# Both masked layers with 512-column products, drained by ScalarE and VectorE in pairs of banks

**Profiler page.** How to read it: one execution, slowest core, us unless ns; L and a number is a source line. 1 busy time by engine, 2 the same in 40 slices (tenths; PEclk the granted TensorE clock), 3 DMA queues, 4 the chain that set the end, 5 groups by cost and what they waited for, 6 DMA issues and landing times.

```text
span 730.8 us, 11138 instructions
## 1 busy us (share of the span) xinstructions
PE 722.3 (99%) x4299; PEld 642.6 (88%) x4299; DVE 536.4 (73%) x613; ACT 403.9 (55%) x512; POOL 112.7 (15%) x213
## 2 busy tenths in 40 slices
PE   8899999999999999999999999999999999999998
PEld 6788888888999999888888888888889999988886
DVE  4899789967898997993866888591289799658022
ACT  4665546445688996645344554433359799553210
POOL 4003111131111111141340050000001112001010
PEclk9999999999999999999999999999999999999999
DMA  8887999498489879789997699935537997755532
GB/s 302 291 325 226 370 335 413 154 372 312 166 290 355 299 242 352 271 288 406 409 406 236 231 282 401 386 112 198 199 119 261 319 328 268 267 216 173 192 135 105
DMA packets 62103, 201.11 MB, mean 275 GB/s; under 512 B 8210, under 2 KB 15122, under 8 KB 62050
## 3 DMA queue, kind: packets, MB, share of 16 engines
q1 hardware_dynamic: 42882, 131.35, 50.6%
q0 software_dynamic: 18592, 68.51, 25.9%
q10 hardware_dynamic: 576, 0.52, 0.2%
HBM read 153.70 MB, written 46.66 MB: 274 GB/s over the span
## 4 chain that ended last, share of the span: by engine, by line
PE 93%; DMA 4%; DVE 1%; SPq 1%; issue 0%; ACT 0%; POOL 0%
PE bank_pair L1313 17%; PE bank_pair L1251 15%; PE bank_pair L1234 13%; PE bank_pair L1233 13%; PE bank_pair L1235 13%; PE bank_pair L1320 8%; PE bank_pair L1265 8%; PE bank_pair L1344 3%; DMA w_lo_f<-w_dram 3%; PE bank_pair L1351 2%; DMA val<-x_dram 1%; DVE w_lo L882 0%; DVE act_f L1009 0%; SPq L391 0%; DVE lora_h L1051 0%
## 5 line engine op out<-in xcount | busy, mean ns | idle before, releaser
L882 DVE TENSOR_TENSOR w_lo<-w_lo_f,w_hi 128x1024 fp32r<-128x1024 f32 x146 | 177.7, 1219 | 44.6 <-ACT w_hi L607 44.6
L607 ACT ACTIVATE w_hi<-w_lo_f 128x1024 fp32r<-128x1024 f32 (+1 forms) x150 | 155.5, 1041 | 90.7 <-PE bank_pair L1265 30.4
L1233 PE MATMUL bank_pair<-act,w_hi 128*128 128x512 f32 x448 | 174.8, 390 | 0.0
L1234 PE MATMUL bank_pair<-act,w_hi 128*128 128x512 f32 x448 | 174.8, 390 | 0.0
L1235 PE MATMUL bank_pair<-act,w_lo 128*128 128x512 f32 x448 | 174.3, 389 | 0.0
L1251 PE MATMUL bank_pair<-act,w_hi 128*128 128x512 f32 x512 | 131.2, 398 | 2.8 <-ACT w_hi L607 2.4
L1313 PE MATMUL bank_pair<-act,w_hi 128*128 128x256 f32 x1024 | 133.3, 283 | 0.0
L1313 PEld LDWEIGHTS bank_pair<-act,w_hi 128*128 128x128 f32 x1024 | 127.5, 192 | 0.0
L604 ACT ACTIVATE val<-bank_pair,bias 128x512 f32<-128x512 f32 x96 | 64.1, 681 | 87.2 <-PE bank_pair L1235 78.4
L1251 PEld LDWEIGHTS bank_pair<-act,w_hi 128*128 128x128 f32 x512 | 93.3, 192 | 20.7 <-ACT w_hi L607 3.3
L929 DVE SCALAR_TENSOR_TENSOR w_lo_f<-w_lo_f,coeff_sb,aux 128x1024 f32<-128x1024 f32 x64 | 81.9, 1279 | 30.2 <-ACT w_lo_f L636 28.3
(11 more groups left out here) (54 smaller groups left out, 538.9 us busy)
## 6 DMA issues: line engine op xcount, KB each, us to landing
w_lo_f<-w_dram SPq DMA_DIRECT2D x90, 512.0 KB, 6.1
w_lo_f<-mask_dram SPq DMA_DIRECT2D x64, 512.0 KB, 4.2
kept_hi<-w_hi POOLq DMA_DIRECT2D x28, 512.0 KB, 6.3
kept_lo<-w_lo POOLq DMA_DIRECT2D x28, 512.0 KB, 7.7
aux<-w_dram POOLq DMA_DIRECT2D x32, 448.0 KB, 5.0
w_lo<-kept_lo SPq DMA_DIRECT2D x28, 512.0 KB, 3.7
w_hi<-kept_hi SPq DMA_DIRECT2D x28, 512.0 KB, 4.6
kept_b<-lora_b POOLq DMA_DIRECT2D x32, 256.0 KB, 9.6
```

Source lines behind the costliest of these rows:

```text
L607: return nc.scalar.activation(dst, src, ACT.Copy, scale=scale)
L882: tt(lo_slot(u), src, hi_slot(u).bitcast(F32), ALU.subtract).then_inc(split_ready, 1)
L1233: nc.tensor.matmul(dst, lhs_hi, moving_hi, start=start, stop=False, skip_group_check=more)
L1234: nc.tensor.matmul(dst, lhs_hi, moving_lo, start=False, stop=False, skip_group_check=more)
```

**Starting point.**

| what | value |
|---|---|
| time, median of 3 runs | 732.46 us (731.81 to 735.02) |
| the profiled execution: its own time | 732.59 us |
| its span in the trace | 730.8 us, 11138 instructions |
| TensorE products (PE) busy | 722.3 us (99%) |
| VectorE (DVE) busy | 536.4 us (73%) |
| ScalarE (ACT) busy | 403.9 us (55%) |
| GpSimd (POOL) busy | 112.7 us (15%) |
| mean granted TensorE clock | 0.998 |
| L1313, high weights of layer 2, 256 columns | x1024, 133.3 us busy |
| L1320, low weights of layer 2, 256 columns | x512, 71.9 us busy |
| L1251, high weights of layer 0, 512 columns | x512, 131.2 us busy |
| L1265, low weights of layer 0, 256 columns | x512, 72.9 us busy |
| L604, ScalarE reads a bank and adds the bias | x96, mean 681 ns |
| L1031, VectorE adds a bank to `val` | x64, mean 684 ns |
| L882, VectorE makes a low weight | x146, mean 1219 ns |
| L929, VectorE merges a masked weight | x64, mean 1279 ns |

**Reference program.**

```python
x = x + einsum('bsi,boi->bso', x, weight0[ids0])          # layer 0: one weight per batch
x = x + einsum('bti,oi->bto', x, W1) + b1 + low-rank term  # layer 1: shared weight
sign = (2 * mask - 1)                                      # layer 2: masked
x = x + einsum('bsi,oi->bso', x, W2) + b2 + einsum('bsi,bio->bso', x, sign) * coeff[:, None, None]
x = x + einsum('bsd,od->bso', x, W3) + b3 + low-rank term  # layer 3: shared weight
```

**Change tried.** In layer 2 of both groups, a high weight is multiplied once with the 512 columns of `both_parts` in place of twice with 256. A unit then fills a bank and a tile a pair of banks, of which the kernel has four, so a tile's banks are wanted again after 4 tiles (8 before). The drain of a tile takes two steps: ScalarE adds the bias to the left halves of the two banks and writes `val`, then VectorE adds the right halves to `val` (`drain_low`), as it does in layer 0. The split of the result (`result_hi`, `result_lo`) moves to the end of the iteration, behind the second weight. The waits for free banks at the start of layer 2 and of layer 3 follow the new places of the tiles. Layer 0 keeps its banks and its work.

```diff
--- before.py
+++ after.py
@@ -35,6 +35,8 @@
 COPIES = 4
 FIRST_UNIT = (0, OWN, OWN + PRODUCTS, 2 * OWN + PRODUCTS)
 LORA_SCALE = {1: 2.0, 3: 1.0}
+
+WIDE_GROUPS = (0, 1)
 
 FIRST_UNITS = [(0, 0), (1, 0), (2, 0), (0, 1), (1, 1), (2, 1)]
 
@@ -237,6 +239,7 @@
         summed_weights = sem("summed_weights")
         weight_step = sem("weight_step")
         own_drained = sem("own_drained")
+        masked_begun = sem("masked_begun")
         own_hi = sem("own_hi")
         own_split = sem("own_split")
         x_hi = sem("x_hi")
@@ -329,12 +332,16 @@
 
             return (banks[0:4], banks[4:8]) if layer == 1 else (banks[4:8], banks[0:4])
 
-        def own_bank(t):
-            return banks[(t + 4) % 8]
-
-        def own_pair(t, h):
-
-            return bank_pairs[t % 4][:, :].rearrange("p (b h n) -> p b h n", b=PAIR, h=2)[:, :, h, :]
+        def pair_at(layer, t):
+
+            return (t + layer) % 4
+
+        def own_bank(layer, t, b):
+            return banks[2 * pair_at(layer, t) + b]
+
+        def own_pair(layer, t, h):
+
+            return bank_pairs[pair_at(layer, t)][:, :].rearrange("p (b h n) -> p b h n", b=PAIR, h=2)[:, :, h, :]
 
         @block.sync
         def _(sp):
@@ -645,8 +652,8 @@
             def masked_drain(g, t):
                 j, o = 1 - t // OT, t % OT
                 act_e.wait_ge(units_done, unit(g, 2, 2 * t + 1) + 1)
-                identity(val_tile(o, j), own_bank(t)[:, :],
-                         bias[:, OT + o:OT + o + 1]).then_inc(own_drained, 1)
+                identity(by_batch(val_tile(o, j)), own_pair(2, t, 0), bias[:, OT + o:OT + o + 1]).then_inc(
+                    masked_begun if g in WIDE_GROUPS else own_drained, 1)
 
             def result_hi(g, layer, t):
                 j, o = 1 - t // OT, t % OT
@@ -737,10 +744,11 @@
                             merged_weight(g, i)
                         if i == 2 * t + HI - 1 and t and layer == 2:
                             masked_drain(g, t - 1)
-                            result_hi(g, layer, t - 1)
+                            if g not in WIDE_GROUPS:
+                                result_hi(g, layer, t - 1)
                         if layer == 2 and i + AHEAD < OWN:
                             sign(g, i + AHEAD)
-                    if layer == 0 and t:
+                    if t and (layer == 0 or g in WIDE_GROUPS):
                         result_hi(g, layer, t - 1)
                     if layer == 0 and g == 0:
                         for o in range(OT):
@@ -941,12 +949,17 @@
                 dve.wait_ge(units_done, unit(g, 0, last_unit(g, 0, t)) + 1)
                 if g:
                     dve.wait_ge(val_loaded[t], 16)
-                tt(by_batch(val_tile(o, j)), own_pair(t, 0), by_batch(val_tile(o, j)), ALU.add).then_inc(half_drained, 1)
-
-            def drain_low(g, t):
+                tt(by_batch(val_tile(o, j)), own_pair(0, t, 0), by_batch(val_tile(o, j)), ALU.add).then_inc(half_drained, 1)
+
+            def drain_low(g, layer, t):
                 j, o = 1 - t // OT, t % OT
-                dve.wait_ge(half_drained, TILES * g + t + 1)
-                tt(by_batch(val_tile(o, j)), own_pair(t, 1), by_batch(val_tile(o, j)), ALU.add).then_inc(own_drained, 1)
+                if layer == 0:
+                    dve.wait_ge(half_drained, TILES * g + t + 1)
+                else:
+
+                    dve.wait_ge(masked_begun, TILES * WIDE_GROUPS.index(g) + t + 1)
+                tt(by_batch(val_tile(o, j)), own_pair(layer, t, 1), by_batch(val_tile(o, j)), ALU.add).then_inc(
+                    own_drained, 1)
 
             def result_lo(g, layer, t):
                 j, o = 1 - t // OT, t % OT
@@ -1074,11 +1087,11 @@
                         if layer == 2 and i + AHEAD < OWN:
                             merge(g, i + AHEAD)
                         if i == 2 * t + HI - 1 and t:
-                            if layer == 0:
-                                drain_low(g, t - 1)
+                            if layer == 0 or g in WIDE_GROUPS:
+                                drain_low(g, layer, t - 1)
                             else:
                                 result_lo(g, layer, t - 1)
-                    if layer == 0 and t:
+                    if t and (layer == 0 or g in WIDE_GROUPS):
                         result_lo(g, layer, t - 1)
                     if layer == 0 and g == 0:
                         for o in range(OT):
@@ -1097,7 +1110,9 @@
                                 lora_b_part(g, l)
                 if layer == 0:
                     drain(g, TILES - 1)
-                    drain_low(g, TILES - 1)
+                    drain_low(g, layer, TILES - 1)
+                elif g in WIDE_GROUPS:
+                    drain_low(g, layer, TILES - 1)
                 result_lo(g, layer, TILES - 1)
 
             def next_weights(g, layer, i):
@@ -1282,16 +1297,13 @@
                 for i in range(OWN):
                     t, b = own_at(g, layer, i)
                     j, o = 1 - t // OT, t % OT
-                    ring = 8 if layer else 4
-                    if b == 0 and t >= ring:
-                        pe.wait_ge(own_drained, own_tiles(g, layer) + t - ring + 1)
-                    elif b == 0 and layer:
-
-                        pe.wait_ge(sum_done, sum_at(g, 1, (1, 2) if t < 4 else (2, 1), t % 4))
-                    elif b == 0 and g:
-
+                    if b == 0 and t >= 4:
+                        pe.wait_ge(own_drained, own_tiles(g, layer) + t - 4 + 1)
+                    elif b == 0 and (g or layer):
+
+                        before = (g, 1) if layer else (g - 1, 3)
                         for m in (0, 1):
-                            pe.wait_ge(sum_done, sum_at(g - 1, 3, (1, 2) if t < 2 else (2, 1), 2 * (t % 2) + m))
+                            pe.wait_ge(sum_done, sum_at(*before, (1, 2) if t < 2 else (2, 1), 2 * (t % 2) + m))
                     u = unit(g, layer, i)
                     if layer == 0:
                         for ks in halves if u < IN_PARTS else (halves[0] + halves[1],):
@@ -1308,16 +1320,20 @@
                             c = (k // HT + 1, j + 1)
                             pe.wait_ge(c_split, 4 * HT * g + HT * FINISHED.index(c) + M_AT[k % HT] + 1)
                         s = SLOTS[g, layer][k // HT + 1, j + 1]
+                        col = (k - o) % KT
+                        w = hi_slot(u)[:, col * P:(col + 1) * P]
+                        if g in WIDE_GROUPS:
+                            nc.tensor.matmul(own_bank(layer, t, b)[:, :], w, both_parts(s, k % HT, b),
+                                             start=n == 0, stop=False)
+                            continue
                         for h in range(2):
-                            col = (k - o) % KT
-                            nc.tensor.matmul(own_bank(t)[:, b * TOKENS:(b + 1) * TOKENS],
-                                             hi_slot(u)[:, col * P:(col + 1) * P], part(s, k % HT, h)[:, b, :],
+                            nc.tensor.matmul(own_bank(layer, t, b)[:, 0:TOKENS], w, part(s, k % HT, h)[:, b, :],
                                              start=n == h == 0, stop=False)
                     pe.wait_ge(split_ready, split_units(g, layer, i))
                     for n, k in enumerate(ks):
                         s = SLOTS[g, layer][k // HT + 1, j + 1]
                         col = (k - o) % KT
-                        last = nc.tensor.matmul(own_bank(t)[:, b * TOKENS:(b + 1) * TOKENS],
+                        last = nc.tensor.matmul(own_bank(layer, t, b)[:, 0:TOKENS],
                                                 lo_slot(u)[:, col * P:(col + 1) * P], part(s, k % HT, 0)[:, b, :],
                                                 start=False, stop=n == KT - 1)
                     last.then_inc(units_done, 1)
@@ -1366,7 +1382,7 @@
 
                 def bank_free(n):
 
-                    pe.wait_ge(own_drained, drained + (TILES - 4 + n // 2 if layer == 1 else OT + n) + 1)
+                    pe.wait_ge(own_drained, drained + TILES - 4 + n // 2 + 1)
 
                 for m in range(HT):
                     bank_free(m)
```

**Effect.** About level: a run takes 0.39% more time than it did.

The changed kernel takes 736.57 us, the median of 22 runs (730.85 to 740.6), against 732.93 us before (22 runs, 730.92 to 736.52). The ratio is 1.0039, with a 95% interval of 1.0024 to 1.0054: 0.4% slower. The profiled execution took 737.28 us, its span is 735.5 us. What follows about stages comes from one profiled execution of each kernel.

What follows compares the result with a forecast made beforehand. TensorE was taken to set layer 2's pace until VectorE's lead ran out, then VectorE at 5.9 us per tile. Gains of 1.5 us in the first group and 0 in the second gave 732.5 - 1.5 = 731.0 us, range 727.0 to 736.5.

Steps and rivals of the forecast that it cites:

- TensorE's saving: Layer 2, both groups: the wide product saves 0.087 us per unit, 5.6 us over 64 units, if nothing else holds TensorE up.
- VectorE's pace: Layer 2: one added operation, some 0.60 us back to back, takes VectorE's round per tile from 5.27 to about 5.9 us.
- The way to 739 us: Layer 2: new ScalarE-VectorE handshakes open gaps, VectorE's round becomes 6.2 us per tile, 739 us; chance of slower 0.17.
- What the layers 2 gain: First group's layer 2 gains half, about 1.5 us; the second group's gains 0 of 2.8 us.
- the prediction's working of the lead in the second layer 2: Second group: counting back from the last low weights, 632.3 against 639.2 us, VectorE's lead was about 1 us near unit 11.
- the sum, 732.5 - 1.5 = 731.0 us: Whole kernel: only the first group's layer 2 gain of about 1.5 us is taken off 732.5 us.
- bank waits and the later splits: Claimed to lie behind three tiles of slack and cost nothing.

**Why the prediction was wrong.**

The prediction was 731.0 us, 1.5 us less than before, with a range of 727.0 to 736.5 us; the kernel takes 736.57 us, 0.4% more than before. The direction was wrong, and the time lies just outside the range.

**The main cause.** The change gives VectorE one more operation per tile of layer 2, 0.68 us long, on an engine that was nearly full. Its round for a tile grows from 5.27 to 5.86 us, more than the 5.59 us that TensorE now needs. Once its lead is used up, VectorE sets the pace of layer 2, and it enters the next layer late, where TensorE waits for it. With that operation taken out and all else of the change kept, the kernel took 728.45 us, 0.7% less than before, and both layers 2 took 89.39 us (92.16 before, 91.59 and 93.33 with the change). With the operation halved in width and all its waits kept, they took 89.49 and 90.00 us. So in layer 2 it is the length of this operation, and not the banks, the later splits or the handshake. In the first layer 3 the length is not all of it. VectorE enters that layer 2.19 us behind TensorE before and 5.88 us with the change; without the operation it is 3.37 us and with half of it 5.34 us, 0.70 us of which is a wait of the handshake at the last tile.

**TensorE's saving: right.** The wide product was to save 0.087 us per unit, 5.6 us in all. Without VectorE's operation each of the two layers 2 is 2.77 us shorter, 5.5 us together. The Trainium skill ("TensorE: Matmul & The Clock Gate", section "Back-to-back issue gap") gives N / 2.4 + 2.5 ns as the gap of an isolated warm product; by that, one of 512 columns in place of two of 256 would save 2.5 ns, an estimate of 1.3 us over the 512. The trace has 1.84 us for eight wide ones and 1.92 us for sixteen narrow ones, 10 ns saved for each wide one, and decides.

**VectorE's pace: right.** The prediction had 5.9 us per tile and no new gaps in the round; the trace has 5.86. The way to 739 us that it named, a round of 6.2 us because of gaps in the handshakes, didn't happen.

**What the layers 2 gain: too high by 2.1 us.** The prediction gave the first layer 2 half of its saving, 1.5 us, and the second nothing. The first gained 0.6 us and the second lost 1.2 us. How it would come about was right. TensorE starts a unit every 2.79 us as long as VectorE has a lead, that is, has the low weights ready before TensorE wants them. The lead lasts for 24 of the 32 units in the first layer 2. In the second it lasts for 11; there VectorE stands 4.6 us for a late mask, which uses it up. From there on a unit takes 2.93 us, half of VectorE's 5.86 us per tile and more than the old 2.88. What the round of the prediction didn't hold is one more operation, the split of the next layer's low-rank weights (L1049), which VectorE makes once in each layer 2. Before, it cost nothing; with the lead gone, the unit behind it takes 3.54 us in the first layer 2 and 3.55 in the second (timelines of VectorE and TensorE, kernel after):

```profile
261.71 0.69 DVE L1049 TENSOR_TENSOR lora_a<-lora_a_raw,lora_a 128x512 fp32r<-128x512 f32 x1
...
263.59 1.22 PE L1336 MATMUL bank_pair<-act,w_lo 128*128 128x256 f32 x8 [0.41 <-DVE w_lo L890]
```

There is also a slip in the prediction's working of the lead in the second layer 2: 639.2 - 632.3 = 6.9 us at the end, less ten tiles of 0.49 us, leaves 2.0 us at unit 11 and not about 1; the trace before has 2.1 us at the unit after it. Its conclusion, that the lead is gone from there on, holds all the same.

**The step that failed: the sum, 732.5 - 1.5 = 731.0 us, has no term for what comes behind layer 2.** The prediction had VectorE fall back 0.3 us per tile, but it closed the sum at the end of layer 2 and put the effect of a late VectorE on layer 3 at nothing, without a reason. What it did put at nothing by name, bank waits and the later splits, cost at most 0.2 us, by the kernel without VectorE's operation. In the first layer 3 VectorE is full as well, since it makes the weights of that layer there. It enters 2.92 us later than before and carries that to a small product of the layer's low-rank term, which it splits for TensorE. TensorE waits 2.35 us for it (not at all before), and then runs for most of 4 us at the lower clock (granted clock 0.57), 1.7 us more. That layer 3 takes 91.76 us in place of 87.47, and these 4.3 us are the larger part of what the prediction missed. With VectorE's split of that product moved ahead of a sum, the wait and the lower clock both went, but waits of 0.90 and 0.45 us for other work of VectorE came behind them and the layer still took 89.68 us: the debt is the engine's and not that of one instruction.

The traces give a measure of this debt: the time by which VectorE enters the first layer 3 behind TensorE. Behind 2.19 us (before) the layer takes 87.47 us. Behind 3.37 us (without the added operation) it takes 0.19 us more, behind 4.44 us (an operation added to the kernel before) 1.27 more, and behind 5.34 us (half the width) 2.15 more. In each of the three that is what goes beyond 3.2 us. The changed kernel is 5.88 us behind and loses 4.3 us, 2.6 without the 1.7 of the lower clock, and fits as well. So the layer has some 3.2 us to give, an estimate from these traces, and everything beyond reaches the kernel's time.

The second layer 3 shows the other case. There the weights come from memory, VectorE stands idle for 5.32 us before it splits the same product (L1064, timeline of the kernel after), and the layer's length doesn't change (90.81 us before, 90.82 after):

```profile
660.65 1.38 DVE L1064 TENSOR_TENSOR lora_h<-bank_pair,lora_h 32x512 fp32r<-32x512 f32 x2 [5.32 <-ACT lora_h L614]
```

**Neither half of the change is enough for the loss.** The wide products without VectorE's operation make the kernel faster, as said. With an operation of the same length added to the kernel before, where TensorE keeps its narrow pace, the kernel took 734.77 us, 0.13% more (-0.04 to 0.29%), the layers 2 kept their length and layer 3 grew by 1.27 us. The full loss needs a TensorE that comes sooner and a VectorE that comes later.

What stays open: the runs of a kernel spread by 4 to 10 us, and only one execution of each was seen in its stages. How often the wait in layer 3 brings the lower clock with it is not shown. The mean granted clock of every run gives a hint. It was 0.995 or less in 14 of the 22 runs of the changed kernel and in 13 of the 36 runs of the kernel before that were taken beside the experiments. The 14 have a median of 737.7 us and the other 8 one of 733.6 us, against 733.1 us for the other 23 of the kernel before. So much of the loss may come from the lower clock, in some executions and not in others. But the mean doesn't say where in the kernel the clock was low, and the start of the kernel can lower it as well.

**What to carry to other kernels.**

Before speeding up the busiest engine, compare the round of the second busiest, with what the change adds to it, with the new and shorter round of the first: here 5.86 us against 5.59, where 5.27 against 5.76 had been comfortable. Then follow the engine that falls behind past the end of the stage: where the next stage leaves it no idle time, its debt, beyond what slack that stage has, is collected at the first thing that the main engine waits for. Moving that one thing forward brings back only a part. Count every operation of the second engine in the stage, also one that comes only once: as soon as the lead is gone, TensorE pays for it in full.

**What the runs showed of the hardware.**

A wait of 2.35 us on TensorE was followed, 1.3 us after it had started again, by a stretch of 4 us with a granted clock of 0.57, products of 512 columns 0.43 us apart in place of 0.23. Waits of 1.80 us (VectorE's half at half width) and 0.99 us (the extra operation in the kernel before), at the same place, had a granted clock of 1.00 behind them. The layer grew by 4.3 us in the first case, 1.8 times the wait, and by 2.15 and 1.27 us in the others, 1.2 and 1.3 times. A lower clock isn't peculiar to the change: from 20 to 24 us, near the start, it was 0.69 in the kernel before, 0.57 in the kernel after and 1.00 in the one with half the width. The Trainium skill ("TensorE: Matmul & The Clock Gate", section "The HAM clock gate (the "warmup" mystery)") says that the clock follows how busy the engine has lately been and that a 512-column product starts every 426.7 ns at the lower level. The trace agrees with the spacing, 0.43 us. The fall behind the wait fits the first statement, but no run here shows what decides whether it comes.

A VectorE addition from PSUM is 0.68 us long for 512 columns and 0.41 us for 256, and 0.60 and 0.34 us back to back. Halving the columns took 0.26 us off the time from one to the next.
